# The fourth attention takes over the norm and the turn of the slot mixer's tokens; the recurrent cell's constants follow the last logits

## The chip, the cores and the metric

The kernel runs on one core of one Trainium2 chip. The metric is the device time of one execution in microseconds (us); lower is better. TensorE is PE in the rows (PEld is its weight load), VectorE is DVE, ScalarE is ACT, GpSimd is POOL, and SyncE (SP) issues the DMAs.

## The reference, cut to what matters

Four decoder layers work on x of 16 batches (B) by 100 tokens (T) by 256 channels (D), in float32. Each layer adds a gated cross attention to a context of 361 tokens, then a gated mixture. The fourth mixture is a slot mixer. What enters it is each token after a layer norm:

```python
mu, var = mean(x), var(x); x = (x - mu) / sqrt(var + 1e-5)      # per token
h = gelu(concat(x, mean(slot_init)) @ w1 + b1)                   # 128 channels
logits = (h @ w2 + b2) / (abs(tau) + 0.1)                        # 64 slots
alpha = softmax over the 8 largest logits, zero elsewhere
si = (alpha^T @ x) / (sum(alpha) + 1e-8)                         # per batch and slot
gi, gh = si @ Wih.T + bih, slot_init @ Whh.T + bhh               # gated recurrent cell
S = cell(gi, gh, slot_init);  S' = S + attention among slots;  y = layernorm(S') @ wvp + bvp
out = (alpha @ y) @ wo + bo;  x = x + gate * out
```

`gh` is the same for every batch. It is the "recurrent cell's constants" of the title (`GH` in the kernel).

## The kernel before

The program is one block per engine, each with its instructions in a fixed order written out by hand; engines meet only at counting semaphores (`wait_ge`, `then_inc`). Eight phases follow each other: attention 0, mixture 0, ..., attention 3 (phase 6), slot mixer (phase 7). Every engine waits at `begin` until all have ended the phase before.

**The fourth attention** (L is 3, one head) takes one batch t a round, in `attend(t, ...)`. DVE's order in a round is: `maximum(t)` (L1547) over the scores of t; `ln_ctx_norm(t + 1)` (L1484); `norms(t + 2)`, which takes statistics of context and tokens, lets POOL take the power -0.5 (L805, L811), and norms the tokens twice (L1509); `probs_copy(t)` (L1556), the turned probabilities from PSUM; `residual(t - 1)` (L1578 adds the output bias, L1587 adds to X, L1597 takes the new token's statistics into a table `x_st6` of all batches); and `o_scale(t)` (L1563, L1566), the attention's output divided by the sum of its probabilities. PE in its round takes the scores (L2376), `o_turn(t - 1)` (L2416), a step for t + 1, `value` (L2426), more steps, `project` (L2437) into `R_bank`, `probs_turn` (L2391), two more steps and `weigh` (L2407), which waits for L1556. The scores of t + 1 are behind `weigh` of t on PE.

**The slot mixer** starts with DVE's `bn_aggr` of the 16 batches' statistics (L2005), an addition of epsilon, POOL's power over a 100 by 16 tile (L893), and the norm of 16 batches into `XS` (L2033). PE meanwhile computes the cell's constants (L2712, L2714, banks 4 and 5) and the share of the mean slot in `b1` (L2718). PE turns the normed tokens two batches at a time (`tokens_turn`, L2727), ACT copies them to `SXT` (L1241), and for each group g of four batches follow `hidden(g)` (L2737), ACT's `gelu(g)` (L1236) and `slot_logits(g)` (L2745). DVE adds `b2` to eight batches of logits at a time (`biased`, L2045) and chooses the eight largest in parts of four batches (`pick`, L2057 to L2070). ACT's `weights` are the exps (L1256) of a pair of batches, and DVE's `alpha` (L2078, L2081) divides them by their sum. The pairs then go through the cell and the slots' attention, four pairs at once (`SLOTS_AT_ONCE`), in two rounds: `sums` (L2779), `alpha_turn` (L2784), `pooled` on DVE (L2087 to L2091), `pooled_turn` (L2765), `gru_in` (L2770) and so on.

Attentions 1 and 2 already norm and turn the tokens for their mixtures batch by batch, with `mixture_stats` (L1411, L1413), `mixture_rstd` on POOL (L778), `mixture_norm` (L1419), `mixture_turn` on PE (L2244, behind `project`) and `mixture_keep` (L1424).

## Time and profile before

| | us |
|---|---|
| median of 3 runs | 1810.4 (1809.12 to 1813.86) |
| the profiled execution, its own time | 1815.32 |
| its span, first to last instruction | 1813.5 |

| engine | busy us | share of the span |
|---|---|---|
| PE | 1622.6 | 89% |
| DVE | 971.4 | 54% |
| ACT | 627.5 | 35% |
| POOL | 318.5 | 18% |

A share is an average over eight phases with different limits. The fourth attention ends, and the slot mixer starts, at 1656 us of the span. The mean granted TensorE clock was 0.952 of 2.4 GHz.

### The profile page before, as it was taken

What the parts mean: (1) busy time and instruction counts of PE and PEld (TensorE: products, weight loads), DVE (VectorE), ACT (ScalarE), POOL (GpSimd) and SP (SyncE); (2) the same over time, 40 slices, a digit from 0 to 9 for tenths busy, and PEclk for the clock granted to TensorE, in tenths of its full rate; (3) what the DMA queues carried; (4) which work ended last, traced back from release to release, by engine and by line L of the source; (5) the groups of instructions that cost most, each with busy time, mean ns of one, the idle gap of its engine ahead of it and who ended that gap; (6) DMA issues with size and microseconds to landing.
All of it is one profiled execution on the core that took longest, in us unless ns stands there. A gap on an engine that the chain in (4) does not pass through costs nothing.

```text
span 1813.5 us, 30878 instructions
## 1 busy us (share of the span) xinstructions
PE 1622.6 (89%) x9150; PEld 1154.0 (64%) x9150; DVE 971.4 (54%) x3169; ACT 627.5 (35%) x1780; POOL 318.5 (18%) x434
## 2 busy tenths in 40 slices
PE   6898889859999899999999899799998997777787
PEld 2555555659999766666666567577776446665555
DVE  4778787532222244444444435555554667774664
ACT  3545455412333233333333233133331004443232
POOL 4555555220000210000000000100000112122000
PEclk8999999869999999999999899899998999998797
DMA  4000005149999510000000000100000001210000
GB/s 108 15 17 20 20 19 151 58 165 330 312 322 323 178 30 14 12 12 6 12 12 6 1 7 18 32 20 24 18 18 7 23 26 45 88 43 1 1 18 19
DMA packets 86297, 115.80 MB, mean 64 GB/s; under 512 B 16610, under 2 KB 77762, under 8 KB 81090
## 3 DMA queue, kind: packets, MB, share of 16 engines
q1 hardware_dynamic: 82722, 110.43, 19.2%
q0 software_dynamic: 2432, 4.34, 0.8%
q8 instruction: 39, 0.64, 0.1%
q14 instruction: 48, 0.39, 0.1%
q10 hardware_dynamic: 1056, 0.01, 0.0%
HBM read 104.51 MB, written 6.95 MB: 61 GB/s over the span
## 4 chain that ended last, share of the span: by engine, by line
PE 71%; issue 10%; DVE 7%; ACT 4%; DMA 3%; POOL 2%; SPq 1%; ACTq 1%; DVEq 0%; POOLq 0%
PE bank L2294 14%; PE bank L2407 8%; PE bank L2590 6%; PE bank L2380 5%; PE bank L2683 5%; PE bank L2353 5%; PE bank L2391 4%; PE bank L2437 4%; PE bank L2604 3%; PE bank L2636 3%; PE bank L2345 3%; PE bank L2652 2%; PE bank L2770 2%; DMA work<-in_F_b1c 2%; DVE work L1547 1%
## 5 line engine op out<-in xcount | busy, mean ns | idle before, releaser
L1053 ACT ACTIVATE work<-bank,work 100x361 f32<-100x361 f32 (+1 forms) x272 | 159.0, 591 | 256.2 <-DVE work L1547 235.4
L2407 PEld LDWEIGHTS bank<-work 128*100 128x100 f32 x1760 | 183.6, 170 | 58.5 <-issue 31.4
L1556 DVE COPY work<-bank 128x300 f32<-128x300 f32 (+1 forms) x272 | 123.1, 489 | 174.8 <-PE bank L2391 174.0
L2407 PE MATMUL bank<-work 128*100 128x64 f32 (+1 forms) x1760 | 187.0, 257 | 14.9 <-DVE work L1556 14.8
L2590 PE MATMUL bank<-work 128*128 128x128 f32 x1216 | 143.0, 275 | 2.7 <-DMA work<-in_F_b1c 2.7
L1547 DVE TENSOR_REDUCE work<-bank 100x1 f32<-100x361 f32 x208 | 101.9, 528 | 77.5 <-PE bank L2380 66.5
L2590 PEld LDWEIGHTS bank<-work 128*128 128x128 f32 x1216 | 140.6, 192 | 4.4 <-ACT work L1185 1.9
L1899 DVE SCALAR_TENSOR_TENSOR work<-bank,work 128x128 f32<-128x128 f32 x160 | 56.1, 351 | 161.3 <-PE bank L2590 147.0
L2380 PE MATMUL bank<-work 64*100 64x361 f32 (+1 forms) x512 | 119.4, 544 | 1.1 <-ACT work L1038 0.6
L811 POOL TENSOR_TENSOR work<-work,neg_half 100x1 f32<-100x1 f32 x96 | 52.8, 550 | 373.0 <-DVE work L1503 372.3
L2294 PE MATMUL bank<-L_WkvT,work 96*128 96x512 f32 x192 | 98.2, 637 | 15.6 <-ACT work L1014 14.7
L2391 PE MATMUL bank<-ident,work 100*128 100x100 f32 x880 | 103.8, 252 | 8.6 <-ACT work L1053 7.7
L1185 ACT ACTIVATE work<-bank,work 128x128 f32<-128x128 f32 x160 | 58.8, 368 | 146.0 <-PE bank L2590 141.0
L2391 PEld LDWEIGHTS bank<-ident,work 100*128 100x128 f32 x880 | 87.2, 145 | 22.1 <-ACT work L1053 13.0
L2683 PE MATMUL bank<-F_weight,work 128*128 128x512 f32 (+1 forms) x208 | 94.6, 615 | 0.0
L2294 PE MATMUL bank<-L_Wv,work 96*128 96x512 f32 x192 | 91.8, 602 | 0.0
L2353 PE MATMUL bank<-work,L_Wk 96*128 96x361 f32 x256 | 91.1, 491 | 0.8 <-DVEq L1460 0.8
L839 POOL TENSOR_TENSOR work<-work,neg_half 128x4 f32<-128x4 f32 x80 | 81.8, 1022 | 13.7 <-DVE work L1529 11.4
L1043 ACT COPY work<-bank 128x512 f32<-128x512 f32 (+1 forms) x96 | 46.0, 479 | 101.4 <-PE bank L2294 99.4
L2604 PE MATMUL bank<-work 128*128 128x256 f32 x320 | 72.5, 380 | 0.5 <-DVE work L1899 0.5
L2683 PEld LDWEIGHTS bank<-F_weight,work 128*128 128x128 f32 (+1 forms) x208 | 39.8, 194 | 50.3 <-issue 42.7
L2353 PEld LDWEIGHTS bank<-work,L_Wk 96*128 96x128 f32 x256 | 45.9, 194 | 36.8 <-issue 16.4
(313 smaller groups left out, 2866.8 us busy)
## 6 DMA issues: line engine op xcount, KB each, us to landing
work<-in_F_w SPq DMA_DIRECT2D x58, 1024.0 KB, 5.7
work<-in_ctxT SPq DMA_DIRECT2D x64, 135.4 KB, 2.2
work<-in_ctx SPq DMA_DIRECT2D x32, 192.0 KB, 2.5
work<-in_F_b SPq DMA_DIRECT2D x20, 128.0 KB, 6.5
work<-sorted_x SPq DMA_DIRECT2D x20, 128.0 KB, 2.8
sorted_y<-work SPq DMA_DIRECT2D x20, 128.0 KB, 6.1
work<-in_ctx SPq DMA_DIRECT2D x32, 78.8 KB, 2.4
F_weight<-in_F_w SPq DMA_DIRECT2D x2, 1024.0 KB, 6.5
```

The source lines that it names most:

```text
L839: nc.gpsimd.tensor_tensor(rr[j][:, 4 * k:4 * k + 4], rr[j][:, 4 * k:4 * k + 4], neg_half[:, 0:4], ALU.pow).then_inc(s.rqk.sem, 1)
L1053: nc.scalar.activation(pr[:, 0:NK], S_bank[k][0:T, 0:NK], ACT.Exp, bias=nmax[k][0:T, :], accum_out=rsum[j][0:T, h:h + 1]).then_inc(s.exped ...
L1547: nc.vector.tensor_reduce(nmax[k][0:T, :], S_bank[k][0:T, 0:NK], axis=AXX, op=ALU.max, negate=True).then_inc(s.maxed.sem, 1)
L1556: nc.vector.tensor_copy(PT[k][:, 0:CH, :], PT_bank[k][:, 0:CH * T].rearrange("p (c t) -> p c t", c=CH)).then_inc(s.probs_copied.sem, 1)
L2294: ins = mm(dst[0:m_out, 0:n_out], lhs(c), w[0:parts[c], c, 0:n_out], start=(c == 0), stop=(c == 1))
L2353: ins = mm(dst[:, 0:NC], wk[L][0:CW[c], c, m * P:(m + 1) * P], CT[j][0:CW[c], c, 0:NC], start=(c == 0), stop=(c == 1))
L2380: ins = nc.tensor.matmul(S_bank[k][0:T, 0:NK], QT[j][b:b + W, m, :], kt(L, j)[b:b + W, m, 0:NK], start=True, stop=True)
L2391: ins = nc.tensor.transpose(PT_bank[k][:, c * T:(c + 1) * T], PR[k][0:T, c, :], ident[0:T, 0:T])
L2407: ins = nc.tensor.matmul(to, PT[k][:, c, :], values, start=(c == 0), stop=(c == CH - 1))
L2590: ins = nc.tensor.matmul(bank[to + f % 2][:, 0:P], first_weights(i, j)[:, c, col:col + P], TT[j][:, c, :], start=(c == 0), stop=(c == 1))
L2604: ins = nc.tensor.matmul(bank[6 + j][:, 0:D], AC[j][:, f, :], W2[j][:, f, :], start=(f == 0), stop=(f == HID0 // P - 1))
L2683: ins = nc.tensor.matmul(bank[3 + q % Y_BANKS][0:k, :], GXT[:, c, i * P:i * P + k], lin2[:, c, 2 * g:2 * g + 2, :].rearrange("p e n -> p ( ...
```

## The change

Three things are done. **(a)** The fourth attention now treats its tokens as attentions 1 and 2 do: `residual(t - 1)` also copies the turned tokens of t - 2 to `SXT` (`mixture_keep`) and takes mean and variance (`mixture_stats`); `mixture_norm(t - 1)` writes the normed tokens to `GN`, ahead of `o_scale(t)`; `project` on PE turns them; POOL takes the power and copies `GN` to `XS`. The last batch's turn is left to the mixer. **(b)** The cell's constants move from the mixer's start behind the last `slot_logits` on PE, and behind the last `alpha` of the first round on DVE, into banks 5 and 3. **(c)** Between the choices of the first eight batches, DVE now does `biased(1)` and two `alpha`s. Buffers move so that `XS` and `SXT` can be written while the attention runs.

```diff
+            def mixture_tokens(L, t):
+                mixture_rstd(L, t)
+                if L == 3:
+                    wait_count(pool, mx3.ln_x, 3 * (t + 1))
+                    nc.gpsimd.tensor_copy(XS[0:T, bass.ds(t, 1), 0:D], GN[0:T, :].rearrange("p (o d) -> p o d", o=1)
+                                          ).then_inc(mx3.bo_added, 1)
...
                 s = mixture[L]
                 wait_count(dve, s.rstd_x, t + 1)
+                if L == 3:
+                    wait_count(dve, s.bo_added, t)
                 nc.vector.tensor_scalar(GN[0:T, :], X[0:T, bass.ds(t, 1), :].rearrange("p o d -> p (o d)"),
...
-                    if L in (1, 2) and not (isinstance(t, int) and t == 0):
+                    if L > 0 and not (isinstance(t, int) and t == 0):
                         mixture_keep(L, t - 1, R_bank)
...
-                    if L in (1, 2):
+                    if L > 0:
                         mixture_stats(L, t)
...
                             if h == 0 and started:
                                 residual(t - 1, 1 - j)
+                        if started:
+                            mixture_norm(L, t - 1)
...
-                    if L in (1, 2) and not (isinstance(t, int) and t == 0):
+                    if L > 0 and not (isinstance(t, int) and t == 0):
                         ins = mixture_turn(L, t - 1, R_bank)
...
             def slot_mixer():
                 s = mx3
                 begin(dve, 7)
-                wait_for(dve, at[3].x_stats, B)
-                for t in range(B):
-                    nc.vector.bn_aggr(Fmv[0:T, t, :], x_st6[0:T, t, :]).then_inc(s.ln_x, 1)
-                dve.wait_ge(s.ln_x, B)
-                nc.vector.tensor_scalar(Frs[0:T, :], Fmv[0:T, :, 1], LN_EPS, None, ALU.add).then_inc(s.ln_x, 1)
+                mixture_norm(3, B - 1)
...
+                def gru_constants():
+                    dve.wait_ge(s.const_sums, 2)
+                    nc.vector.tensor_tensor(GH[:, 0:512], bank[5][:, :], Sbhh[:, 0:512], ALU.add).then_inc(s.consts, 1)
+                    nc.vector.tensor_tensor(GH[:, 512:768], bank[3][:, 0:D], Sbhh[:, 512:768], ALU.add).then_inc(s.consts, 1)
+                    dve.wait_ge(s.consts, 10)
+                    nc.vector.tensor_tensor(GH[:, 0:512], GH[:, 0:512], Sbih[:, 0:512], ALU.add).then_inc(s.consts, 1)
+                    dve.wait_ge(s.consts, 11)
...
                 biased(0)
                 pick(0)
+                biased(1)
+                alpha(0, 0)
+                alpha(1, 1)
                 pick(1)
-                biased(1)
-                each(0, alpha)
+                alpha(2, 2)
+                alpha(3, 3)
+                gru_constants()
...
                 def alpha_turn(u, k):
+                    if u == 0:
+                        pe.wait_ge(s.consts, 10)
```

**DVE in a round of the fourth attention.** The rows are those of the last rounds, which are written out without a loop. Before, from `probs_copy` to the next `maximum`:

```order
L1556 COPY work<-bank 128x300
L1578 TENSOR_TENSOR work<-bank,L_bo 100x256
L1587 SCALAR_TENSOR_TENSOR X<-work,gates,X 100x256
L1597 BN_STATS x_st<-X 100x6
L1563 RECIPROCAL work<-work 100x1
L1566 TENSOR_SCALAR work<-bank,work 100x192
L1547 TENSOR_REDUCE work<-bank 100x1
```

And the same stretch of the change, where all lines have other numbers (L1551 is `probs_copy`, L1419 `mixture_keep`, L1404 and L1406 `mixture_stats`, L1414 `mixture_norm`, L1561 `o_scale`, L1542 `maximum`):

```order
L1551 COPY work<-bank 128x300
L1573 TENSOR_TENSOR work<-bank,L_bo 100x256
L1419 COPY work<-bank 128x2x100
L1582 SCALAR_TENSOR_TENSOR X<-work,gates,X 100x256
L1591 BN_STATS work<-X 100x6
L1404 BN_AGGR work<-work 100x2
L1406 TENSOR_SCALAR work<-work 100x1
L1414 TENSOR_SCALAR work<-X,work 100x256
L1558 RECIPROCAL work<-work 100x1
L1561 TENSOR_SCALAR work<-bank,work 100x192
L1542 TENSOR_REDUCE work<-bank 100x1
```

Four instructions are new, all of them between `probs_copy` and `maximum`, three of them one behind the other ahead of `o_scale`; L1414 waits for POOL's power of what L1406 wrote.

**PE at the mixer's start.** Before:

```order
L2712 MATMUL bank<-work 128x512 x2
L2714 MATMUL bank<-work 128x256 x2
L2718 MATMUL bank<-work 128x1 x2
L2727 MATMUL bank<-ident,work 128x100 x16
L2737 MATMUL bank<-work 128x400 x2
L2727 MATMUL bank<-ident,work 128x100 x8
L2737 MATMUL bank<-work 128x400 x2
L2745 MATMUL bank<-work 100x64 x4
```

And of the change, up to the first `sums` (L2719 is the share in `b1`, L2728 `hidden`, L2241 the turn of the last batch, L2736 `slot_logits`, L2712 and L2714 the cell's constants, L2767 `sums`):

```order
L2719 MATMUL bank<-work 128x1 x2
L2728 MATMUL bank<-work 128x400 x2
L2241 MATMUL bank<-ident,work 128x100 x2
L2728 MATMUL bank<-work 128x400 x2
L2736 MATMUL bank<-work 100x64 x4
...
L2736 MATMUL bank<-work 100x64 x8
L2712 MATMUL bank<-work 128x512 x2
L2714 MATMUL bank<-work 128x256 x2
L2767 MATMUL bank<-work 128x257 x8
```

The 32 turns are gone but for two, and the constants stand last instead of first.

**DVE at the choices.** Before, from the end of `pick(0)` (L2070) over `pick(1)` and `biased(1)` (L2045) to the first `alpha`s:

```order
L2070 SCALAR_TENSOR_TENSOR work<-work 100x256
L2057 MAX work<-work 100x8 x4
L2060 MATCH_REPLACE work<-work 100x64 x4
L2064 TENSOR_TENSOR work<-work 100x256
L2067 TENSOR_TENSOR work<-work 100x256
L2070 SCALAR_TENSOR_TENSOR work<-work 100x256
L2045 TENSOR_TENSOR work<-bank,work 100x512
L2078 RECIPROCAL work<-work 100x2
L2081 TENSOR_SCALAR work<-work 100x64 x2
```

And of the change, from the same place on (L2063 ends `pick(0)`, L2038 is `biased(1)`, L2071 and L2074 are an `alpha`, L2050 starts `pick(1)`):

```order
L2063 SCALAR_TENSOR_TENSOR work<-work 100x256
L2038 TENSOR_TENSOR work<-bank,work 100x512
L2071 RECIPROCAL work<-work 100x2
L2074 TENSOR_SCALAR work<-work 100x64 x2
L2071 RECIPROCAL work<-work 100x2
L2074 TENSOR_SCALAR work<-work 100x64 x2
L2050 MAX work<-work 100x8 x4
L2053 MATCH_REPLACE work<-work 100x64 x4
```

Two `alpha`s, which wait for ACT's exps, now stand ahead of `pick(1)`. On ACT, the load of the table of Gelu, which stood behind the first four copies of turned tokens, now stands behind the waits for `hidden(0)` and for `Sb1`.

## Rows read from the trace of the kernel before

**Rows 1.** Timeline of DVE, fourth attention, one round: start us, us, engine, line, shapes, [idle before].

```profile
1581.54 0.47 DVE L1556 COPY work<-bank 128x300 f32<-128x300 f32 x1
1581.92 0.42 DVE L1578 TENSOR_TENSOR work<-bank,L_bo 100x256 f32<-100x256 f32 x1
...
1583.50 0.15 DVE L1563 RECIPROCAL work<-work 100x1 f32<-100x1 f32 x1
...
1584.53 0.53 DVE L1547 TENSOR_REDUCE work<-bank 100x1 f32<-100x361 f32 x1 [0.44 <-PE bank L2376]
...
1591.09 0.41 DVE L1509 TENSOR_SCALAR work<-work 100x256 f32<-100x256 f32 x1 [0.66 <-POOL work L811]
1591.42 0.46 DVE L1556 COPY work<-bank 128x300 f32<-128x300 f32 x1
```

**Rows 2.** Groups of DVE, 1512 to 1632 us: busy us, mean ns | idle before.

```profile
L1547 DVE TENSOR_REDUCE work<-bank 100x1 f32<-100x361 f32 x12 | 6.4, 534 | 5.4 <-PE bank L2376 5.4
```

**Rows 3.** Timeline of DVE, third attention, one residual with `mixture_stats`.

```profile
1259.66 0.41 DVE L1578 TENSOR_TENSOR work<-bank,L_bo 100x256 f32<-100x256 f32 x1
...
1261.59 0.15 DVE L1413 TENSOR_SCALAR work<-work 100x1 f32<-100x1 f32 x1
```

**Rows 4.** Timeline of PE, the same round of the fourth attention.

```profile
1584.34 0.34 PE L2416 MATMUL bank<-ident,work 100*96 100x100 f32 x2
1584.51 0.33 PE L2288 MATMUL bank<-ident,work 100*128 100x100 f32 x2
...
1591.94 1.22 PE L2407 MATMUL bank<-work 128*100 128x192 f32 x6 [0.76 <-DVE work L1556]
```

**Rows 5.** Timeline of DVE, the last round and the last residual.

```profile
1646.86 0.47 DVE L1556 COPY work<-bank 128x300 f32<-128x300 f32 x1 [3.66 <-PE bank L2391]
...
1648.64 0.16 DVE L1563 RECIPROCAL work<-work 100x1 f32<-100x1 f32 x1
...
1654.49 0.42 DVE L1578 TENSOR_TENSOR work<-bank,L_bo 100x256 f32<-100x256 f32 x1 [5.24 <-PE bank L2437]
```

**Rows 6.** Windows: length, busy of PE, PEld, DVE, ACT, POOL, clock, DMA.

```profile
1650.00:1652.00 2.00, 1.23 (x8) 0.98 (x8) 0.00 (x0) 0.69 (x3) 0.00 (x0) 0.86 0.00 0
```

**Rows 7.** Timeline of all engines, the mixer's start up to `biased(0)`.

```profile
1656.08 3.78 PE L2712 MATMUL bank<-work 128*128 128x512 f32 x4 [1.62 <-DVEq L544]
1656.18 1.17 DVE L2005 BATCH_NORM_AGGREGATE work<-x_st 100x2 f32<-100x6 f32 x16 [0.21 <-DVEq L544]
...
1658.44 0.17 DVE L2019 TENSOR_SCALAR work<-work 128x2 f32<-128x2 f32 x1
...
1660.93 1.00 PEld L2718 LDWEIGHTS bank<-work 128*128 128x128 f32 x4
...
1662.05 0.69 DVE L2028 TENSOR_TENSOR work<-bank,work 128x512 f32<-128x512 f32 x1 [2.75 <-PE bank L2718]
...
1666.23 2.66 PE L2737 MATMUL bank<-work 128*128 128x400 f32 x4
...
1669.42 1.53 PE L2737 MATMUL bank<-work 128*128 128x400 f32 x4
...
1670.79 0.84 PE L2745 MATMUL bank<-work 128*100 128x64 f32 x8
...
1674.47 0.69 DVE L2045 TENSOR_TENSOR work<-bank,work 100x512 f32<-100x512 f32 x1 [4.71 <-PE bank L2745]
```

**Rows 8.** Timeline from `pick(0)`'s end to the first `gru_in`.

```profile
1678.28 1.28 ACT L1256 ACT_TABLE_LOAD   x1 [1.89 <-DVE work L2070]
...
1682.44 6.95 PE L2779 MATMUL bank<-work 100*128 100x257 f32 x16 [5.07 <-DVE work L2081]
...
1691.86 10.56 PE L2770 MATMUL bank<-work 128*128 128x512 f32 x32
```

**Rows 9.** Groups of ACT, 1678 to 1684 us: the exps of four pairs.

```profile
L1256 ACT ACTIVATE work<-work 100x64 f32<-100x64 f32 x8 | 2.7, 337 | 0.2 <-DVE work L2070 0.2
```

**Rows 10.** Timeline of DVE, an addition beside POOL's additions of the output bias.

```profile
1668.23 1.53 DVE L2037 TENSOR_TENSOR work<-work 128x512 f32<-128x512 f32 x1
```

More of the change, by code:

```diff
@@ L438, in flamingo_kernel @@
         B1_first = area.take(2 * HID0 // P)
-        Fmv, Frs = area.take(B, 2), area.take(B)
         area.at = attention_end
@@ L456, in flamingo_kernel @@
         area.at = 0
-        XS = area.take(B, D + 1)
         MEAN = area.take(2, 1)
@@ L463, in flamingo_kernel @@
         pairs_at = area.at
-        SXT = area.take(2, NTOK)
         HG = area.take(NTOK)
@@ L492, in pair_buffers @@
             return w
-        pair = [pair_buffers(k) for k in range(SLOTS_AT_ONCE)]
-        assert area.at >= unused_by_3 and area.at >= pairs_at + 3 * NTOK
+        pair = [pair_buffers(k) for k in range(2)]
+        assert pairs_at + NTOK <= unused_by_3 and area.at <= unused_by_3
+        area.at = unused_by_3
+        XS = area.take(B, D + 1)
         SI, SIT = area.take(D), area.take(2, P)
@@ L503, in flamingo_kernel @@
         TAU = area.take(2)
+        late_at = area.at
+        SXT = area.take(2, NTOK)
+        assert area.at <= attention_end + 2 * NTOK
+        area.at = late_at
+        pair += [pair_buffers(k) for k in range(2, SLOTS_AT_ONCE)]
+        assert area.at <= attention_end + 2 * NTOK
         slot_loads = []
@@ L871, in attention @@
                     three_deep(pool, attend, lambda t, j: None)
-                elif L == 3:
-                    with pool.Fori(0, B // 2 - 1) as i:
-                        for j in range(2):
-                            norms(2 * i + j + 2, j)
                 else:
@@ L935, in slot_mixer @@
                 s = mx3
-                rstd_x(s, 7, last=False)
+                begin(pool, 7)
+                mixture_tokens(3, B - 1)
                 pool.wait_ge(s.bo_scaled, 1)
-                pool.wait_ge(s.ln_x, 2 * B + 1)
                 for u in range(B // 2):
@@ L1234, in gelu @@
                     if g == 0:
-                        act.wait_ge(s.consts, 9)
+                        act.wait_ge(s.consts, 8)
                     nc.scalar.activation(HG[:, g * GROUP:(g + 1) * GROUP], bank[2 + g % 2][:, 0:GROUP], ACT.Gelu, bias=Sb1[:, 0:1]
                                          ).then_inc(s.gelu, 1)
-                for u in range(B // 2):
-                    act.wait_ge(s.x_turned, u + 1)
-                    nc.scalar.copy(SXT[:, :, 2 * T * u:2 * T * (u + 1)].rearrange("p c (m t) -> p m c t", m=2),
-                                   bank[u % 2][:, 0:4 * T].rearrange("p (m c t) -> p m c t", m=2, c=2)).then_inc(s.x_copied, 1)
-                    if u in (3, 5):
-                        gelu((u - 3) // 2)
-                gelu(2)
-                gelu(3)
+                for g in range(B // 4):
+                    gelu(g)
                 def weights(u, k):
@@ L2027, in slot_mixer @@
                 dve.wait_ge(s.const_sums, 1)
[L2028 removed]
                 nc.vector.tensor_tensor(Sb1[:, :], bank[6][:, 0:1], Sb1[:, :], ALU.add).then_inc(s.consts, 1)
[L2031 to L2038 removed]
+                dve.wait_ge(s.x_turned, 1)
+                mixture_keep(3, B - 1, bank[0])
+                def gru_constants():
[5 more added lines that the diff above has]
+                    dve.wait_ge(s.consts, 11)
                 HB = B // SLOT_ROUNDS
@@ L2710, in slot_mixer, with gru_constants @@
                 mm, tr = nc.tensor.matmul, nc.tensor.transpose
-                for c in range(2):
-                    mm(bank[4][:, :], SIT[:, c, :], SWhh[:, c, 0:512], start=(c == 0), stop=(c == 1))
-                for c in range(2):
-                    mm(bank[5][:, 0:D], SIT[:, c, :], SWhh[:, c, 512:768], start=(c == 0), stop=(c == 1))
+                def gru_constants():
+                    for c in range(2):
+                        mm(bank[5][:, :], SIT[:, c, :], SWhh[:, c, 0:512], start=(c == 0), stop=(c == 1))
+                    for c in range(2):
+                        ins = mm(bank[3][:, 0:D], SIT[:, c, :], SWhh[:, c, 512:768], start=(c == 0), stop=(c == 1))
+                    ins.then_inc(s.const_sums, 1)
                 pe.wait_ge(s.consts, 4)
@@ L2746, in slot_logits @@
                            start=True, stop=True).then_inc(s.logits, 1)
-                for u in range(4):
-                    tokens_turn(u)
                 hidden(0)
-                for u in range(4, 6):
-                    tokens_turn(u)
+                mixture_turn(3, B - 1, bank[0]).then_inc(s.x_turned, 1)
                 hidden(1)
                 slot_logits(0)
-                for u in range(6, 8):
-                    tokens_turn(u)
                 hidden(2)
```

45 lines of the change are left out of this document (11 added, 34 removed).

## The prediction, made before the changed kernel was run

> **What bounds the kernel now.** I read the busy shares first and set them aside: PE's 89% is a mean over phases. The change touches two stretches, so I went to the timeline of each.
>
> In the fourth attention I followed one engine through a round, DVE. From one `probs_copy` (L1556) to the next 9.88 us pass [rows 1]. DVE never waits there for work that PE has yet to catch up on, but for three short answers: 0.44 us for the scores ahead of `maximum`, and POOL's power ahead of two norms (0.66 us, one of them shown). The wait for the scores is a fixed link: 12 of them took 5.4 us, 0.45 each, so the rounds are alike [rows 2]. PE in turn waits for DVE: `weigh` stood 0.76 us until `probs_copy` was done [rows 4]. So DVE's row of instructions sets the round, and what is put between `probs_copy` and `maximum` lengthens it once the 0.44 us are used up.
>
> In the slot mixer I read all engines from the phase's start. 18.4 us lie between the start (1656.07) and `biased(0)` at 1674.47 [rows 7]. They hold PE's constants, two norms of all batches, and turns, copies, `hidden` and `gelu` in a chain. This is what the change wants to shorten. Behind it come the choices, and `gru_in` starts 17.4 us after `biased(0)` [rows 7, 8].
>
> **(a) A round of the fourth attention.** Before, `maximum` started 2.61 us after L1578 [rows 1]. Now:
> - L1578 to the end of the variance's addition: the third attention has the same instructions, `mixture_keep` among them, in 1.93 us, start to start [rows 3].
> - the addition itself 0.15, and POOL's power 0.66: 0.81. In the third attention two copies lie over this wait. Here the norm follows at once.
> - `mixture_norm` to the reciprocal: 0.33, as between L1509 and L1556 [rows 1].
> - reciprocal and scale: 1.03 us less the 0.44 of waiting, 0.59 [rows 1].
>
> Together 3.66 instead of 2.61: **1.05 us a round**, though 1.1 us of work and 0.66 of waiting are added, since 0.44 of idleness is consumed. The bounds are 0 (everything hides) and 1.05 plus a blocked DVE instruction (below). I take 1.05, because the sum is made of rows of the same instructions. PE does not soften it: `o_turn` comes at 3.7 instead of 2.42 us after L1578, 1.3 later, and the two turns add 0.17 (the distance of two such pairs) [rows 4]. PE was ready for `weigh` at 9.26 us; it would be at 10.7, still ahead of DVE's 11.1. From t = 1 to 13 there are 12 such rounds: **12.6 us**. POOL's copy to `XS` starts when the norm is done and has some 4 us until the next power is wanted; it costs nothing as long as it blocks nobody.
>
> **(a) The attention's end.** With no norms for later batches PE and ACT carry the chain: +1.3 for `o_turn(13)`, +0.17 twice for the turns in `project(13)` and `project(14)`. In the last round the reciprocal started 1.78 us after L1556, when `weigh` was done [rows 5]; now DVE gets there after 0.38 + 1.93 + 0.81 + 0.33 = 3.45: +1.67. During this longer pause PE's clock will be at 1.2 GHz earlier. It fell within the window that holds the last `value` (mean 0.86), whose eight instructions still took 1.23 us [rows 6]; doubled, +1.0 (0 to 1.2). The turns in the last `project` at half the clock: +0.35. The last residual ended the phase 1.58 us after L1578 started [rows 5, 7]; with the copy and the statistics it is 1.93 + 0.15 + 0.10: +0.6. Sum **5.3**. The attention becomes 17.9 us longer (14 to 20).
>
> **The mixer up to `biased(0)`.** Start S. POOL's power with its wait (0.66) and the last norm (0.41) [rows 1] reach S + 1.1. In their place fell the 16 aggregations and the addition, 1.3 us [rows 7], so the mean slot is scaled at S + 2.2 instead of 2.5. The share in `b1` takes 1.12 us from the first weight load to DVE's answer [rows 7]: S + 3.3. `hidden(0)` at half the clock, 2.66 [rows 7] and its lead: S + 6.1. The turn of the last batch 0.35: 6.5. `hidden(1)`, still at half the clock: 9.1. Gelu's table load now stands behind `hidden(0)`; a load takes 1.28 us [rows 8], which leaves 1.7 us for the activation before PE asks for it. Then at the full clock `slot_logits(0)` 0.84, `hidden(2)` 1.53, `slot_logits(1)` 0.84 [rows 7]: S + 12.4. Against 18.4 this is **-6.0** (-7.5 if the clock rises one group sooner, -4.5 if one later).
>
> The row says 1.28 us for a table load. The Trainium skill ("ScalarE: Activation LUTs", What ACT_TABLE_LOAD costs) agrees on 1283 ns for the load but adds a drain of about 1380 ns, 2.66 us a switch. By that section `slot_logits(0)` would wait some 0.4 us more and the net loss would be 14.3; the load of [rows 8] is followed by an exp without such a gap, so I leave it out.
>
> **The choices.** Count from `biased(0)`, T. `pick(0)` ends at T + 3.8, then the table of exp, 1.28 [rows 8], then pairs of exps at 0.68 (two of 0.34) [rows 9]. So the first `alpha` is at T + 5.9, DVE having idled 1.4 us behind `biased(1)`; the second ends at 7.1; `pick(1)` takes 3.0 as `pick(0)` did: 10.1; the third and fourth `alpha` wait for their exps and end at 12.1; `GH` takes three additions, 1.8 (one of 512 columns is 0.69 [rows 7]): 13.9. Then `pooled` four times at 0.82 and its turn: `gru_in` at about T + 17.9, where it was 17.4. Before, PE bound this stretch, with eight `sums` at half the clock (6.95 us [rows 8]); now DVE does. But PE will have been idle by fits, so that `gru_in` may start at half the clock, when it ran at full before (10.56 us for four pairs, 2.64 each [rows 8]). That is up to 2.6 more. From +0.5 to +3 I take **+2.0**. The constants themselves (2.6 us at the full clock) lie in PE's idleness while DVE chooses. From the cell's first additions on everything is as before.
>
> **Sum.** 12.6 + 5.3 - 6.0 + 2.0 = +13.9: span 1813.5 to 1827.4, the profiled execution's 1815.32 to 1829.2, and the median of the runs, which lies 4.9 under it, 1810.4 to **1824**.
>
> **Rivals.**
> - *The added work is absorbed* (not slower). Place: the stretch between L1556 and L1547. If the rounds were paced by something other than DVE's order, the round would stay 9.88 and 12.6 falls away: 1811.7. For it: DVE's three waits make over 1.7 us a round idle. Against: the instructions are in order, two of the waits lie behind the added work, and PE waits for DVE [rows 4]. It decides below (5.4 + 6.0 - 2.0 - 5.3)/12 = 0.34 us a round; faster by over 0.3% it is only if the mixer also gives back all of 6.0 and more.
> - *POOL's copy blocks DVE* (slower still). Place: the copy to `XS` beside L1484. An addition of 512 columns took 1.53 us beside POOL's additions [rows 10], its like with one input in PSUM 0.69 [rows 7]: 0.84 lost. Thirteen times this is 10.9: 1835. Against: the copy starts with reciprocal and scale, which read PSUM, and L1484 is 1 us later. The Trainium skill ("SBUF — State Buffer", Who interferes with whom) has this as a rule: the two share one pair of ports as an exclusive lock, held for an instruction by a DVE operation with two SBUF inputs or in a two-port mode. [Rows 10] fits; by the rule it strikes here only if the copy is still running at L1484.
> - *The choices cost what the start saves*. Place: `alpha` waiting for exps ahead of `pick(1)`. If the clock is late in both places: -4.5 and +3, net +16.4, 1827; if early in both, -7.5 and +0.5, net +10.9, 1821. Both still fall to the forecast's side.
>
> **How the numbers follow.** Forecast with its clock variants (1818 to 1830): 0.80. Absorbed: 0.11, of which 0.05 faster by over 0.3% and 0.06 within. Port lock: 0.07. Another small loss within 0.3%: 0.02. 0.3%, 5.4 us, is about what can be told from no change. Slower 0.87, same 0.08, faster 0.05. The range 1815 to 1831 leaves out the absorbed case and the port lock in full, and takes in the bounds of the end (14 to 20), the start and the choices.
>
> **What would show it.** L1551 to L1551 in the rounds should be 10.9 us, with no wait of PE left ahead of `maximum` and 0.66 of POOL ahead of L1414; attention 3 ends at about 1674 instead of 1656; `biased(0)` 12.4 us behind that; DVE idle 1.4 us behind `biased(1)`; `gru_in` 18 to 20 us behind `biased(0)`. Rounds of 10 us, or of over 11.5, would prove me wrong on the largest term.

## The result, and the profile after

The changed kernel took 1836.4 us (median of 4 runs, 1830.0 to 1839.7) against 1809.8 of the kernel before beside it (4 runs, 1808.0 to 1813.9): ratio 1.0142, 95% interval 1.0114 to 1.0169, so 1.4% slower. Forecast were 1824 us and a range from 1815 to 1831: the direction was right, the size too small. In a later session (the experiment `after_again`) the ratio was 1.0090 (1.0064 to 1.0116). One of the ten runs of a later experiment, `filler`, fell into a slower state of the chip and is left out of its ratio and median.

The profiled execution of the changed kernel took 1836.6 us, its span is 1834.8. Single executions differ more than I had allowed for, and the traces show where: in the thirteen executions profiled for this case, the first `probs_copy` of the fourth attention, ahead of which nothing is changed, starts anywhere from 1492.9 to 1508.0 us. From there to the start of DVE's last instruction the kernel before took 306.82 us in one execution and 306.80 in another. I therefore compare this changed stretch, and take the medians for the total.

| us | before | after |
|---|---|---|
| first to last `probs_copy` of the fourth attention | 143.95 | 161.84 |
| from there to `biased(0)` | 27.61 | 24.60 |
| `biased(0)` to the first product of `gru_in` | 17.39 | 20.13 |
| from there to the start of DVE's last instruction | 117.87 | 118.12 |
| sum | 306.82 | 324.69 |

DVE in one round of the fourth attention of the changed kernel, which answers to [rows 1] (start us, us, engine, line, shapes, idle before in brackets):

```profile
1582.01 0.46 DVE L1551 COPY work<-bank 128x300 f32<-128x300 f32 x1
1582.39 0.42 DVE L1573 TENSOR_TENSOR work<-bank,L_bo 100x256 f32<-100x256 f32 x1
1582.72 0.36 DVE L1419 COPY work<-bank 128x200 f32 x1
...
1584.31 0.15 DVE L1406 TENSOR_SCALAR work<-work 100x1 f32<-100x1 f32 x1
1585.13 0.41 DVE L1414 TENSOR_SCALAR work<-X,work 100x256 f32 x1 [0.66 <-POOL work L782]
1585.45 0.16 DVE L1558 RECIPROCAL work<-work 100x1 f32<-100x1 f32 x1
1585.65 0.42 DVE L1561 TENSOR_SCALAR work<-bank,work 100x192 f32<-100x192 f32 x1
1586.17 0.53 DVE L1542 TENSOR_REDUCE work<-bank 100x1 f32<-100x361 f32 x1
1586.62 0.95 DVE L1479 TENSOR_SCALAR work<-work 128x192 f32<-128x192 f32 x3
...
1593.48 0.47 DVE L1551 COPY work<-bank 128x300 f32<-128x300 f32 x1 [0.44 <-PE bank L2388]
```

From the residual (L1573) to `maximum` (L1542) 3.78 us pass, where it was 2.61, and the wait for the scores is gone from it: the added wait for POOL's power (0.66) and the copy, the statistics and the norm stand in its place. That is the forecast round, and in nine of the fifteen rounds, which I call clean below, it is all: 10.75 to 10.98 from L1551 to L1551, where before most had 9.77 to 9.89. This round took 11.47. At its end DVE waits 0.44 us for PE's turn of the probabilities (L2388), which it did nowhere in [rows 1].

PE in the same round, which answers to [rows 4]:

```profile
1586.21 0.37 PE L2413 MATMUL bank<-ident,work 100*96 100x100 f32 x2 [1.25 <-DVE work L1561]
...
1587.50 2.03 PE L2423 MATMUL bank<-work,L_Wv 96*128 96x100 f32 x8 [0.68 <-ACT work L1063]
1589.33 1.49 PE L2278 MATMUL bank<-ident,work 128*96 128x128 f32 x6
1590.61 1.91 PE L2434 MATMUL bank<-L_Wo,work 128*100 128x256 f32 x4
```

PE now stands idle for 1.25 us ahead of `o_turn` (L2413), since O is scaled only behind the norm. In [rows 4] there was no wait in that place; its wait, 0.76, stood ahead of `weigh`. Behind the idleness `value` (L2423) takes 2.03 us for eight matmuls; at the full clock the same eight take 1.14 (`norm_later`, below). The windows over it (length; busy of PE, PEld, DVE, ACT, POOL; clock; DMA):

```profile
1580.00:1584.00 4.00, 3.16 (x23) 2.69 (x23) 3.06 (x10) 0.96 (x4) 0.54 (x1) 1.00 0.30 105
1584.00:1588.00 4.00, 2.08 (x10) 1.09 (x9) 3.07 (x11) 1.30 (x5) 0.94 (x2) 0.93 0.00 0
1588.00:1592.00 4.00, 4.00 (x18) 3.54 (x18) 2.78 (x13) 2.52 (x7) 1.41 (x2) 0.50 0.64 205
```

PE is busy for 2.08 of the four microseconds with the gap, then the granted clock is 0.50, which is 1.2 GHz, with PE busy all the time. PE falls behind, and DVE waits for it. Over 1512 to 1632 us the mean granted clock was 1.00 in the kernel before and is 0.93 here.

The mixer's start, all engines, which answers to [rows 7]:

```profile
1680.83 0.54 POOL L782 TENSOR_TENSOR work<-work,neg_half 100x1 f32<-100x1 f32 x1 [8.67 <-DVEq L548]
...
1683.08 0.98 PE L2719 MATMUL bank<-work 128*128 128x1 f32 x4 [4.53 <-DVE work L2011]
...
1683.93 3.01 PE L2728 MATMUL bank<-work 128*128 128x400 f32 x4
...
1687.10 1.28 ACT L1235 ACT_TABLE_LOAD   x1 [10.96 <-PE bank L2728]
...
1689.78 0.87 PE L2736 MATMUL bank<-work 128*100 128x64 f32 x8
...
1692.76 0.69 DVE L2038 TENSOR_TENSOR work<-bank,work 100x512 f32<-100x512 f32 x1 [5.08 <-PE bank L2736]
```

The phase starts at 1680.75, so `biased(0)` (L2038) comes 12.0 us later, where it was 18.4. The chain is the one that I had worked out: `hidden(0)` ends 6.2 us behind the start (6.1 forecast), `hidden(1)` 9.2 (9.1).

The choices, DVE and PE, which answers to [rows 8]:

```profile
1698.56 0.17 DVE L2071 RECIPROCAL work<-work 100x2 f32<-100x2 f32 x1 [1.45 <-ACT work L1249]
...
1699.23 2.01 PE L2767 MATMUL bank<-work 100*128 100x257 f32 x8 [0.87 <-DVE work L2074]
...
1704.22 3.80 PE L2767 MATMUL bank<-work 100*128 100x257 f32 x8 [2.99 <-DVE work L2074]
...
1707.81 3.58 PE L2774 MATMUL bank<-ident,work 100*128 100x100 f32 x16
...
1712.89 1.01 PE L2757 MATMUL bank<-work 128*128 128x512 f32 x1
```

The first half of `sums` (L2767) runs at the full clock. Then PE waits 2.99 us, since the third `alpha` stands behind `pick(1)`; the second half takes 3.80 us and the turn of the alphas 3.58, both at half the clock (the granted clock is 0.50 from 1704.76 to 1712.76).

### The profile page after: what moved, and what is told of

The parts are those of the page before. It is cut to its first block, busy times and chain, and to the rows that moved or that the text cites. A ratio compares the mean times of both kernels' runs of the same rounds, so it can differ in the third digit from the quotient of the medians.

```text
span 1834.8 us, 31017 instructions
## 1 busy us (share of the span) xinstructions
PE 1640.8 (89%) x9150; PEld 1166.9 (64%) x9150; DVE 979.7 (53%) x3200; ACT 623.6 (34%) x1772; POOL 331.2 (18%) x465
## 3 DMA queue, kind: packets, MB, share of 16 engines
HBM read 104.51 MB, written 6.95 MB: 61 GB/s over the span
## 4 chain that ended last, share of the span: by engine, by line
PE 72%; issue 10%; DVE 7%; ACT 4%; POOL 3%; DMA 2%; ACTq 0%; SPq 0%; DVEq 0%; POOLq 0%
PE bank L2291 14%; PE bank L2404 8%; PE bank L2587 7%; PE bank L2377 5%; PE bank L2680 5%; PE bank L2350 5%; PE bank L2388 4%; PE bank L2434 4%; PE bank L2601 3%; PE bank L2633 3%; PE bank L2342 3%; PE bank L2649 2%; PE bank L2757 2%; DVE work L1542 1%; ACT work L1052 1%
## 5 line engine op out<-in xcount | busy, mean ns | idle before, releaser
L1551 DVE COPY work<-bank 128x300 f32<-128x300 f32 (+1 forms) x272 | 123.3, 490 | 179.1 <-PE bank L2388 178.4
L1542 DVE TENSOR_REDUCE work<-bank 100x1 f32<-100x361 f32 x208 | 101.8, 528 | 72.1 <-PE bank L2377 65.6
L823 POOL TENSOR_TENSOR work<-work,neg_half 100x1 f32<-100x1 f32 x96 | 52.4, 545 | 372.1 <-DVE work L1498 370.4
L2388 PE MATMUL bank<-ident,work 100*128 100x100 f32 x880 | 105.1, 254 | 8.0 <-ACT work L1052 7.1
L2388 PEld LDWEIGHTS bank<-ident,work 100*128 100x128 f32 x880 | 87.4, 146 | 19.6 <-ACT work L1052 12.2
L782 POOL TENSOR_TENSOR work<-work,neg_half 100x1 f32<-100x1 f32 x48 | 26.1, 544 | 351.1 <-DVE work L1406 319.5
```

The costliest lines, as they stand in the source:

```text
L1542: nc.vector.tensor_reduce(nmax[k][0:T, :], S_bank[k][0:T, 0:NK], axis=AXX, op=ALU.max, negate=True).then_inc(s.maxed.sem, 1)
L1551: nc.vector.tensor_copy(PT[k][:, 0:CH, :], PT_bank[k][:, 0:CH * T].rearrange("p (c t) -> p c t", c=CH)).then_inc(s.probs_copied.sem, 1)
L2388: ins = nc.tensor.transpose(PT_bank[k][:, c * T:(c + 1) * T], PR[k][0:T, c, :], ident[0:T, 0:T])
```

## The experiments

My theory after this: the changed kernel does what was forecast, and beside it PE's new idleness ahead of `o_turn` lets TensorE's clock fall to 1.2 GHz in some of the rounds. The rival: the falls are chance. Later experiments take the change's second half apart. "Stretch" is the first `probs_copy` of the fourth attention to the start of DVE's last instruction; the ratio is to the kernel before, timed on the same chip. The parts of the stretch are each from one profiled execution.

| kernel | ratio (95%) | 15 rounds | to `biased(0)` | to `gru_in` | rest | stretch |
|---|---|---|---|---|---|---|
| before_again | 1 run | 143.95 | 27.60 | 17.39 | 117.86 | 306.80 |
| after_again | 1.0090 (1.0064 to 1.0116) | 164.61 | 24.34 | 20.13 | 117.66 | 326.74 |
| filler | 1.0061 (1.0038 to 1.0084) | 158.46 | 24.26 | 20.13 | 117.60 | 320.45 |
| norm_later | 1.0019 (0.9997 to 1.0040) | 151.74 | 23.87 | 20.12 | 117.85 | 313.58 |
| longer_wait | 1.0150 (1.0121 to 1.0178) | 173.44 | 25.24 | 17.61 | 118.40 | 334.69 |
| choices_back | 1.0045 (1.0025 to 1.0064) | 159.37 | 23.32 | 14.61 | 116.42 | 313.72 |
| tokens_only | 1.0068 (1.0044 to 1.0091) | 161.79 | 25.22 | 16.83 | 117.37 | 321.21 |
| without_attention | 0.9998 (0.9977 to 1.0019) | 143.94 | 26.61 | 19.52 | 120.11 | 310.18 |
| constants_only | 0.9968 (0.9951 to 0.9986) | 143.91 | 24.94 | 14.81 | 116.51 | 300.17 |
| constants_again | 0.9976 (0.9954 to 0.9998) | 144.90 | 26.61 | 15.75 | 116.98 | 304.24 |
| pool_norm_order | 0.9986 (0.9968 to 1.0004) | 148.29 | 23.06 | 15.75 | 116.90 | 304.00 |

**before_again and after_again.** No edit.

> The kernel before once more, unchanged, for a second profiled execution. If the changed kernel's waits cost TensorE its clock: here again the granted clock is 1.00 all through the fourth attention up to its last two microseconds, and 15 rounds of it (first to last probs_copy of DVE) take 144 us, within 0.5. If the falls of the clock are chance of an execution: this one shows some too, and 15 rounds take 146 to 150 us. Where the first probs_copy of the fourth attention stands (1502.9 before, 1506.3 in the changed kernel) tells whether those 3.4 us, which lie ahead of every changed instruction, are the spread of executions: it would be anywhere from 1500 to 1508.

> The changed kernel once more, unchanged. Clock theory: again 15 rounds take 159 to 163 us, most of them 10.75 to 10.95, and some of them 0.5 to 1 longer where the granted clock is below 1.00; median 20 to 28 above the kernel before. Chance theory: 15 rounds take 158 us with a clock of 1.00, and the median is 14 to 20 above before.

The windows of 1512 to 1632 us, first of the kernel before, then of the changed one:

```profile
1512.00:1632.00 120.00, 94.52 (x623) 75.16 (x624) 86.53 (x304) 56.79 (x175) 23.20 (x36) 1.00 0.20 61
```

```profile
1512.00:1632.00 120.00, 95.80 (x564) 75.24 (x562) 86.96 (x315) 50.16 (x150) 31.80 (x55) 0.90 0.21 61
```

The kernel before repeated its 15 rounds to the hundredth, at the full clock. The changed one had falls again, in other rounds (five of 11.46 to 11.96), and took 164.61 us, more than I expected. Its median was 17.0 above the kernel before, under my 20 to 28.

All thirteen executions together tell more than these two. From the second round to the thirteenth the granted clock is 1.00 in each of the eight in which PE's gap ahead of `o_turn` is nowhere above 0.41 us. It falls in each of the five whose gaps there are 1.1 to 1.25 us, or 1.81 in `longer_wait`: over 1512 to 1632 us it is 0.93 (the changed kernel, `choices_back`, `tokens_only`), 0.90 (`after_again`) and 0.86 (`longer_wait`). So the falls belong to the gap. Why they come in these rounds and not in others, the runs do not show.

The first round stands apart. It takes 9.6 us at the full clock, but 10.61 and 11.69 in the two executions of the changed kernel, at a clock of 0.88 and 0.80. In `constants_again`, whose fourth attention is the one of the kernel before, it takes 10.58 at 0.88. So that loss comes without the change too. The first `probs_copy` of the fourth attention stood at 1498.99 and 1498.46: the 3.4 us in front of every changed instruction were spread of executions.

**filler.** Does keeping PE busy in the gap hold the clock?

```diff
@@ attend, PE @@
+                    if L == 3 and started:
+                        for _ in range(5):
+                            nc.tensor.matmul(S_bank[1 - j][0:T, 0:P], ident[:, 0:T], ident[:, :], start=True, stop=True)
                     if started:
                         o_turn(t - 1, 1 - j)
```

> The changed kernel with five matmuls of 128 columns on PE in the gap ahead of o_turn of the fourth attention, into the score bank that nobody reads then; nothing uses what they write. They take about 1.1 of the 1.2 us that PE idles. Clock theory: the granted clock stays 1.00 in the fourth attention, all rounds take 10.6 to 10.95, 15 rounds 157.5 to 158.5 us instead of 161.8: 3 to 4 us faster than the changed kernel. Chance theory, or a clock that falls for another reason: the long rounds stay, 0 to 1 us gained. If PE were the engine that paces the round, the fillers would add up to 0.3 a round, 4 us slower.

The windows of 1512 to 1632 us, and two `o_turn`:

```profile
1512.00:1632.00 120.00, 102.20 (x702) 82.83 (x700) 88.88 (x323) 51.92 (x159) 31.67 (x55) 1.00 0.20 61
```

```profile
1575.73 0.38 PE L2413 MATMUL bank<-ident,work 100*96 100x100 f32 x2
1586.58 0.37 PE L2413 MATMUL bank<-ident,work 100*96 100x100 f32 x2 [0.15 <-DVE work L1561]
```

Full clock throughout; behind the second round all are 10.76 to 10.96 up to the end's two. 15 rounds are 3.4 and 6.2 us shorter than in the two executions of the changed kernel, with five matmuls more on PE in each. Of this, 1.0 and 2.1 stand in the first round, so 2.4 and 4.1 are the price of the falls that the gap brings. The medians (1824.0 against 1830.6) say the same, though the two intervals of the ratios overlap. What is left, 158.46 - 143.95 = 14.5, is the price of the added work and wait at the full clock.

**norm_later.** Is it the wait for POOL that the round pays for?

```diff
@@ attend, DVE @@
                     maximum(t, j, 0)
+                    if L == 3 and not (isinstance(t, int) and t < 2):
+                        mixture_norm(L, t - 2)
...
-                        if started:
-                            mixture_norm(L, t - 1)
...
```

> The changed kernel with one edit: in the fourth attention mixture_norm(t - 1) stands behind the next maximum instead of ahead of o_scale, so that POOL's power is long there and o_scale follows the variance's addition at once. Theory that DVE's row sets the round and the wait costs like work: from L1578's start to maximum 2.8 instead of 3.8 us, the norm's 0.33 comes back behind maximum: a round 10.35 instead of 10.9, 13 of them 7 us; PE idles about 0.3 ahead of o_turn instead of 1.2, and the clock stays 1.00, 3.7 more: 8 to 12 us faster than the changed kernel, 10 to 16 slower than before. Rival, that the wait on POOL is not what the round pays for (it is only work that counts): round 10.75 to 10.9, 0 to 2 us faster. Rival, that the clock alone is at stake: rounds 10.9, 3 to 4 us faster.

DVE's row in this kernel, from the variance's addition on, and the windows of 1512 to 1632 us:

```profile
1577.97 0.15 DVE L1406 TENSOR_SCALAR work<-work 100x1 f32<-100x1 f32 x1
1578.05 0.16 DVE L1558 RECIPROCAL work<-work 100x1 f32<-100x1 f32 x1
1578.25 0.42 DVE L1561 TENSOR_SCALAR work<-bank,work 100x192 f32<-100x192 f32 x1
1578.77 0.53 DVE L1542 TENSOR_REDUCE work<-bank 100x1 f32<-100x361 f32 x1
1579.22 0.41 DVE L1414 TENSOR_SCALAR work<-X,work 100x256 f32 x1
```

```profile
1512.00:1632.00 120.00, 94.45 (x609) 72.00 (x608) 94.86 (x336) 52.44 (x162) 34.17 (x58) 1.00 0.20 61
```

No wait is left ahead of the scaling and the token's norm, rounds are 10.28 to 10.42 (10.35 expected), PE idles 0.2 ahead of `o_turn`, and the clock is 1.00. The stretch is 11 and 13 us shorter than the changed kernel's. By the medians it is 15.3, beyond my 8 to 12; against the kernel before, timing alone does not tell it apart, the stretch does (+6.8). So the wait was over half of what a round paid (0.55 of 1.05), and it brought the falls of the clock with it.

**longer_wait.** The other way round: the same DVE work, a longer wait.

```diff
@@ mixture_rstd, POOL @@
                 wait_count(pool, mixture[L].ln_x, 3 * t + 2)
+                if L == 3:
+                    nc.gpsimd.tensor_tensor(GX[0:T, :], bo[3][0:T, :], bo[3][0:T, :], ALU.mult)
                 nc.gpsimd.tensor_tensor(Rrs[0:T, :], Rrs[0:T, :], neg_half[0:T, 0:1], ALU.pow).then_inc(mixture[L].rstd_x, 1)
...
```

> The changed kernel with POOL doing a multiplication of 256 columns (some 0.9 us, nothing uses it) ahead of each power for the mixer's norm, so that DVE's wait in front of mixture_norm grows by it and DVE's work stays the same. Theory that a wait in DVE's row costs like work: a round 11.7 to 11.9 where it was 10.9, 12 to 14 us more, PE idles 2.1 ahead of o_turn, and the granted clock falls in more rounds than before, a further 2 to 10: 14 to 24 us slower than the changed kernel. Rival, that only work counts and part of the wait is hidden: 0 to 6 slower.

DVE's waits in one round (L1553 is `probs_copy`, L1416 the token's norm, L1544 `maximum`; PE's L2390 turns the probabilities, L2375 takes the scores), and the windows of 1512 to 1632 us:

```profile
1588.45 0.47 DVE L1553 COPY work<-bank 128x300 f32<-128x300 f32 x1 [0.44 <-PE bank L2390]
...
1592.15 0.41 DVE L1416 TENSOR_SCALAR work<-X,work 100x256 f32 x1 [1.23 <-POOL work L784]
...
1593.51 0.53 DVE L1544 TENSOR_REDUCE work<-bank 100x1 f32<-100x361 f32 x1 [0.43 <-PE bank L2375]
```

```profile
1512.00:1632.00 120.00, 95.01 (x535) 77.29 (x535) 81.46 (x294) 46.95 (x142) 34.74 (x61) 0.86 0.19 59
```

Rounds are 11.74 to 12.04, 1.1 more than the changed kernel's clean ones, and two things share this. DVE waits 1.23 us for POOL instead of 0.66: 0.57 more, paid in full; the multiplication took 0.61 us, where I had reckoned with 0.9. The rest is the clock (0.86 over the window): from the third `probs_copy` on DVE waits for PE twelve times, 0.32 to 0.62 us, by turns ahead of `probs_copy` and of `maximum`, 5.2 us together. In clean rounds of the changed kernel it waits for PE in neither place. That no round stands out among its neighbours does not mean that the lower clock is free; all of them pay. So my 2 to 10 us for the clock hold, and my price for the wait was too high: the stretch is 8 and 10 us longer than the changed kernel's, not 14 to 24, of which 2.5 are given back at the choices.

**choices_back.** The changed kernel without the new order of the choices.

```diff
@@ slot_mixer, DVE @@
                 pick(0)
-                biased(1)
-                alpha(0, 0)
-                alpha(1, 1)
                 pick(1)
-                alpha(2, 2)
-                alpha(3, 3)
+                biased(1)
+                each(0, alpha)
```

> The changed kernel with the choices in the order of the kernel before: pick(0), pick(1), biased(1), four alpha, and the recurrent cell's constants behind them. Theory: the choices' new order costs what it was charged for, since DVE idles 1.45 us behind biased(1) for a table load and the exps, and pick(1) then stands between the alphas. With the old order that idleness is filled by pick(1): the first product of gru_in comes 15.5 to 18.5 us behind biased(0) instead of 20.1, and the kernel is 1.5 to 4.5 us faster than the changed one. Rival: sums at half the clock and the constants' three additions, not the order, make up the 2.7 us; then 19.5 to 20.5 and within 1 us of the changed kernel.

`gru_in` comes 14.61 us behind `biased(0)`, 5.5 earlier, below even the lower end I had written, and the rest is 1.2 to 1.7 shorter (the runs do not show why). In the kernel before it was 17.39 with this very order, so something else had been hidden there. The next kernel shows what.

**constants_only and constants_again.** The kernel before, with only the recurrent cell's constants moved.

```diff
@@ slot_mixer, PE and DVE of the kernel before @@
-                for c in range(2):
-                    mm(bank[4][:, :], SIT[:, c, :], SWhh[:, c, 0:512], start=(c == 0), stop=(c == 1))
...
                 slot_logits(3)
+                gru_constants()
...
                 each(0, alpha)
+                gru_constants()
...
```

> The kernel before with one part of the change: the recurrent cell's constants behind the last logits on PE and behind the last alpha on DVE; the fourth attention, the turns and the choices' order as before. Theory: PE's 2.6 us (at half the clock up to 5) and DVE's three additions leave the opening chain only in part, since the norms of all batches on DVE stay in front of the turns: biased(0) 16.5 to 18.4 us behind the phase's start instead of 18.4, gru_in 17.4 to 19.2 behind it: within 1.5 us of before. Rival, that the constants were most of what the opening lost: 4 us and more faster.

> The kernel before with only the constants moved, once more: it was 0.32% faster (0.14 to 0.49), while its changed part was 6.6 us shorter in the trace. Theory that the rest is spread of executions and the gain is real: first probs_copy of the fourth attention to the end 300 to 301 us again, 4 to 8 us faster than before. Rival, that the half clock of sums was missing by chance: sums takes 6.9 us again and the gain shrinks to 3.

PE in `constants_only`, from the last logits to the turn of the alphas:

```profile
1665.00 1.94 PE L2720 MATMUL bank<-work 128*128 128x512 f32 x4
...
1666.78 1.03 PE L2722 MATMUL bank<-work 128*128 128x256 f32 x4
...
1670.25 3.75 PE L2789 MATMUL bank<-work 100*128 100x257 f32 x16 [2.44 <-DVE work L2085]
...
1673.83 1.92 PE L2796 MATMUL bank<-ident,work 100*128 100x100 f32 x16
```

The windows over the start of `sums`, first in the kernel before, then in `constants_only`:

```profile
1682.47:1684.47 2.00, 2.00 (x5) 1.63 (x6) 1.40 (x8) 0.13 (x2) 0.00 (x0) 0.50 0.00 0
```

```profile
1670.20:1672.20 2.00, 1.95 (x9) 1.73 (x10) 1.89 (x10) 0.21 (x2) 0.00 (x0) 1.00 0.00 0
```

In the kernel before, PE idled 5.07 us ahead of `sums`, and its 16 matmuls took 6.95 us [rows 8], at half the clock. With the constants in that gap it idles 2.44, and the same 16 take 3.75 at the full clock: the constants are not only free there, here they keep the clock up for what follows. `biased(0)` also comes 2.7 us sooner. My "within 1.5 us" was wrong, the rival was nearer: 6.6 us less in the stretch. The second execution repeated less than half of it: the clock fell inside `sums`, which took 5.43, `biased(0)` came 1.0 sooner, and the stretch was 304.24, 2.6 less and not the 6 I had expected again. Both intervals lie below 1: 0.32% and 0.24% faster, a small gain, but one that the changed kernel does not have. This version beats both kernels.

**without_attention.** That kernel with the new order of the choices.

```diff
                 pick(0)
-                pick(1)
                 biased(1)
-                each(0, alpha)
+                alpha(0, 0)
+                alpha(1, 1)
+                pick(1)
+                alpha(2, 2)
+                alpha(3, 3)
```

> The kernel before with the change's second half alone: the recurrent cell's constants behind the last logits, and the choices in the new order (two alphas between pick(0) and pick(1)); fourth attention and turns as before. Theory that the new order makes the second half of sums late, whatever stands in front: the first product of gru_in 19.5 to 20.3 us behind biased(0) instead of the 14.8 of the kernel with the constants alone, biased(0) itself as there, 2.7 us earlier than before: within 2 us of before, 4 to 6 slower than with the constants alone. Rival, that the order costs only behind the shorter opening of the changed kernel: 15 to 16.5, and 4 to 6 us faster than before.

19.52 behind `biased(0)`, as the theory had it, and the rest of the phase is 3.1 to 3.6 longer too. The stretch is 6 to 10 us longer than with the constants alone, and the ratio is 0.9998: in the stretch the order takes away all that the constants give and 3.4 us more, while the times do not tell this kernel from the one before.

**tokens_only.** The first half of the change alone: constants and choices as before.

> The changed kernel with constants and choices as in the kernel before: only the tokens normed and turned inside the fourth attention. Theory: 15 rounds 159 to 165 us, clock falls in several of them; phase end to biased(0) 12.5 to 14.5 us instead of 10.9 to 12, since PE's constants stand in front of the share in b1 again; product of gru_in 17.4 behind biased(0) as before. From first probs_copy of the fourth attention to the end 323 to 329 us against 306.8, 16 to 22 slower than before. Rival, that the constants' place and the order carry part of the loss: under 14 slower.

```profile
1512.00:1632.00 120.00, 95.14 (x576) 74.90 (x576) 87.41 (x316) 50.86 (x152) 31.70 (x55) 0.93 0.20 61
```

The stretch is 321.21, 14.4 more than before, just under the 16 to 22 I had written; the 15 rounds take 161.79, with the falls. `biased(0)` comes 2.4 us sooner. So turning the tokens in the attention costs 17.8 us in this execution, 1.0 of it in the first round, to save 2.4.

**pool_norm_order.** Can the tokens be turned there without DVE's row paying for it? POOL norms behind its own power, ACT keeps the turned tokens.

```diff
@@ mixture_tokens, POOL @@
+                    nc.gpsimd.tensor_copy(GX[0:T, :].rearrange("p (o d) -> p o d", o=1), X[0:T, bass.ds(t, 1), :]
+                                          ).then_inc(mx3.rstd_x, 1)
...
+                    nc.gpsimd.tensor_scalar(GN[0:T, :], GX[0:T, :],
+                                            Rmv[0:T, 0:1], Rrs[0:T, :], ALU.subtract, ALU.mult).then_inc(mx3.ln_x, 1)
@@ attend, ACT @@
+                        wait_for(act, s.resid, 2 * t - 1)
+                        keep(t - 2, R_bank)
...
```

> The changed kernel with the norm's work taken off DVE's row and its wait removed: in the fourth attention POOL subtracts and scales behind its own power (a copy of the batch, the norm, the copy to XS), ACT keeps the turned tokens where DVE did, DVE has only bn_aggr and the variance's addition more than before; the choices in the order of the kernel before, the constants behind them. Theory that DVE's row sets the round: 0.25 to 0.3 more DVE work against 0.44 of idleness, a round 9.8 to 10.1 as before, clock 1.00, 15 rounds 143.5 to 147.5 us instead of 162; the mixer's opening keeps its 6 us, gru_in at 15.5 to 18 behind biased(0): 3 to 8 us faster than before, 20 to 28 faster than the changed kernel. Rival, that POOL's SBUF traffic blocks DVE: rounds 10.3 to 10.8, and no gain over before. Rival, that PE's turns and ACT's copy set the round: 10.2 and more.

```profile
1512.00:1632.00 120.00, 98.22 (x636) 75.32 (x636) 88.79 (x315) 59.16 (x181) 57.08 (x82) 1.00 0.20 58
```

POOL is busy 57 us where it was 23, the clock is 1.00, and the rounds are 9.80 and 10.19 by turns: nearly the old ones. The 3 to 8 us that I expected over the kernel before did not come: a gain (0.9986, up to 1.0004) is not shown, and the stretch is 3.8 us longer than `constants_only`, equal to `constants_again`. Even without DVE's price the attention becomes 4.3 us longer, 0.9 of it in the first round, and turning early gives back 1.9 or 3.6 (from 24.94 and 26.61 to 23.06).

## Why the prediction was wrong

- **A round, +1.05.** Right in mechanism and nearly in size: 10.75 to 10.98 in clean rounds; `maximum` 3.78 us behind the residual (3.66 forecast), no wait for PE ahead of it, 0.66 for POOL ahead of the norm. `filler`, which leaves DVE's row alone, has 14.5 us more in 15 rounds; the sum had 12.6 and 1.6 for the last `o_turn` and the turns. That these agree is in part luck: the twelve rounds cost 11.7 and the last two 2.8. The "1.1 us of work" in the prediction adds up busy times that overlap; from start to start the four new instructions take 0.8.
- **"PE does not soften it: `o_turn` comes at 3.7 ... 1.3 later".** This is the step that failed. I had the 1.3 us and used them only to ask whether PE would still be ready for `weigh`. PE idles those 1.25 us, and with that the clock falls within the attention: mean 0.93 and 0.90 instead of 1.00, 2.4 and 4.1 us more than at the full clock from the second round on (`filler`). The prediction had looked for the clock only at the attention's end and in the mixer. The term that is missing in the sum is this one, and the bounds of the round (0 to 1.05) should have had it as well. The attention was to become 14 to 20 us longer and became 21.3: 17.9 in the 15 rounds, 3.4 behind them.
- **The attention's end, and the mixer's opening.** 5.3 and -6.0 forecast. From the last `probs_copy` to `biased(0)` it was -3.0; the shares of the sum in it were +3.6 and -6.0, -2.4 together. Measured were +3.4 and -6.4. The other estimate of the table load, with a drain behind it and 0.4 us more, did not come: the load took 1.28, the activation started at once, and `slot_logits(0)` waited for nothing.
- **The choices, +2.0.** 2.7 in the trace. The size was nearly right and its reason only half: I compared with the kernel before, whose `sums` ran at half the clock behind 5.07 us of idleness. The constants alone make it -2.6 and -1.6 (`constants_only`, `constants_again`), so the new order costs 3.8 to 5.5 (`without_attention` and `choices_back`), not 2.0. The clock has a share in that: in `longer_wait`, where it rose earlier, the same order took 17.61 and not 20.13. I had written that PE "will have been idle by fits", and did not see that the moved constants end this for the old order.
- **From the trace to the median.** This is the larger part of the miss, and no step of the mechanism. The medians lie 26.7 us apart, where the sum had 13.9. Of the 26.7, the changed stretch makes 17.9; 3.4 stand ahead of it in the two profiled executions; and 5.4 are there because the profiled execution of the kernel before was 5.6 slower than its median and that of the changed one was at its own. The last two are spread of executions as far as is known: the start of the stretch moves over some 15 us in the thirteen traces, whatever the kernel, and four runs average that only in part. In the other session the same two kernels were 17.0 apart, with 19.9 in the stretch. Against that session the forecast would have been nearer, by luck and with the same step missing.
- **The rivals.** Absorbed: no, the rounds became longer. Port lock: no; POOL's copy (1585.72, 0.40 us) is over before L1479 starts at 1586.62, and that takes 0.95 us for three, as before. In `norm_later` the copy starts at 1579.80, beside L1479: there it takes 0.47 and L1479 1.14, so 0.2 us were the price of meeting, not 0.84. "The choices cost what the start saves" is nearly what the order did: without it (`choices_back`) the stretch is 5.5 us shorter ahead of `gru_in` and 1.2 to 1.7 behind, against the 6.4 that the opening saved. In all it is 11 to 13 us shorter; the others stand in the attention, where this execution had fewer falls, and in the opening.

The Trainium skill ("TensorE: Matmul & The Clock Gate", A second HAM failure mode: psum-queue depth-cycling) tells of a kernel whose TensorE idles briefly between groups of matmuls and whose clock therefore goes to and fro between its two levels. The traces agree: 1.25 us of idleness ahead of `o_turn` with a clock of 0.93 and 0.90, 0.15 to 0.2 with 1.00. It spoke against this change, and the prediction did not weigh it.

## What to carry to other kernels

When an edit makes PE wait at a new place, price the wait twice: what it delays, and what half the clock costs behind it, against the slack PE has there. Work that PE must do anyway (here the constants) is best tried in its longest gap ahead of a chain that it will bound. And a wait in the row of the engine that paces a loop is paid like work: put something between the question to another engine and the use of the answer, here the scaling and the next `maximum`.

## What the runs showed of the hardware

- The granted clock falls behind gaps of about 1.25 us that come at most once in a round of 11 us, but not behind every one: 0.93 and 0.90 of the full clock over 1512 to 1632 us in two executions of one kernel, in different rounds. PE's idleness in a round had grown in sum as well, from 2.0 us (busy for 7.8 of 9.8) to 2.8 (8.1 of 10.9, in rounds at the full clock). No run tells the sum from its lying in one piece.
- A fall need not lengthen its round. In the changed kernel a round with a mean clock of 0.84 takes 10.95 us, as those at 1.00 do; the pair that starts with 0.74 takes 23.3, where a clean pair takes 21.7:

```profile
1560.24:1571.19 10.95, 8.93 (x50) 7.01 (x48) 8.07 (x31) 4.07 (x12) 2.88 (x5) 0.84 0.31 107
...
1582.01:1593.48 11.47, 9.37 (x43) 7.42 (x43) 8.14 (x30) 4.20 (x12) 2.89 (x5) 0.74 0.25 81
1593.48:1605.35 11.87, 9.85 (x69) 8.12 (x68) 8.16 (x29) 5.16 (x16) 2.89 (x5) 0.97 0.19 59
```

- POOL takes 1.63 us for a norm of 100x256 (subtract and scale by a value for each partition), where DVE takes 0.41; its plain copy of that size takes 0.40:

```profile
1576.48 0.40 POOL L788 COPY work<-X 100x256 f32 x1
1577.06 1.63 POOL L792 TENSOR_SCALAR work<-work 100x256 f32<-100x256 f32 x1 [0.18 <-POOL work L788]
```

- A table load of ScalarE took 1.28 us again in the changed kernel, with the activation starting as it ended (1687.10 to 1688.39).
